# Graph network step on one core: split record write, clears and first loads on other engines, window maxima by two scans

## What was changed

In the first block the last 12 of the 48 encoder transfers are issued behind the record write, and that write is made in two transfers, of 112 partitions and of 13. In `message_rows`, VectorE normalizes tiles 0 to 17 and ScalarE tiles 18 to 24 (before, they took turns); ScalarE issues the loads of the second unit of the first four groups; GpSimd clears the last 3 of the row buffers' 260 columns (VectorE cleared 4) and the two `rcb` buffers, and waits for its clears before its first scatter; VectorE clears `agg` behind the 110 groups, where GpSimd did so at the block's start. In `attention`, the maxima of a batch are found by two scans over 8 heads of 9 places each, one forwards and one backwards, with a penalty where the window changes, instead of comparing all 8 units with all 9 places.

```diff
@@ -17,6 +17,7 @@
 NPAD = NT * P
 E = 50000
 EP, EJ = 125, 400
+EW = EP // 16 * 16
 G = 4
 GE = G * P
 NG = (E + NT * (GE - 1)) // GE
@@ -360,16 +361,22 @@
                          zero[:].rearrange("p q r -> p (q r)")).then_inc(s_tail, 16)
             sp.wait_ge(s_zero, 1)
             sp.wait_ge(s_split, 1)
-            for q in range(G):
+
+            def encoder(q):
                 for i in range(3):
                     at = q * 32 + i * PF
                     for j in range(3):
                         sp.dma_start(ewz[at + 3 * j:at + 3 * j + 3, q, :], encb[0:3, i, :]).then_inc(s_out, 16)
                     sp.dma_start(ewz[at + 9:at + 10, q, :], encb[3:4, i, :]).then_inc(s_out, 16)
+
+            for q in range(G - 1):
+                encoder(q)
             sp.wait_ge(s_of, 5)
             sp.wait_ge(s_rec, 1)
-            sp.dma_start(tab1[0:E].rearrange("(p j) r -> p j r", p=EP), rec1[:EP]).then_inc(s_tail, 16)
-            sp.wait_ge(s_tail, 48)
+            for lo, hi in ((0, EW), (EW, EP)):
+                sp.dma_start(tab1[lo * EJ:hi * EJ].rearrange("(p j) r -> p j r", j=EJ), rec1[lo:hi]).then_inc(s_tail, 16)
+            encoder(G - 1)
+            sp.wait_ge(s_tail, 64)
             sp.wait_ge(s_out, 16 * 12 * G)
 
 
@@ -473,7 +480,7 @@
 
     H8 = H
     RO, RL, ES, SR = 4, 7, 8, 3 * BG
-    RS, late, AHEAD = RO + RL, E0 // 2, 3
+    RS, late, AHEAD, OWN = RO + RL, E0 // 2, 3, 18
     (home, starti), (nhome, nbucket), (hgb, gb) = starts, buckets, gbs
     sorted1 = a.sb("sorted1", [P, SR, G * 8])
     et = [a.sb(f"et{s}", [P, ET], BF16) for s in range(ES)]
@@ -497,8 +504,8 @@
      s_line, s_seg, s_back, s_isend, s_cnt, s_penn, s_clear, s_lines) = (a.sem(m) for m in (
          "chain", "ix", "hot", "turned", "hott", "eth", "mm", "rw", "id", "go", "fields", "rcb", "rct", "place", "prep",
          "line", "seg", "back", "isend", "cnt", "penn", "clear", "lines"))
-    s_shift, s_n, s_agg, s_here, s_sum, s_took, s_bias = (
-        a.sem(m) for m in ("shift", "n", "agg", "here", "sum", "took", "bias"))
+    s_shift, s_n, s_agg, s_here, s_sum, s_took, s_bias, s_blank = (
+        a.sem(m) for m in ("shift", "n", "agg", "here", "sum", "took", "bias", "blank"))
     s_rows = [a.sem(f"rows{s}") for s in range(RS)]
     s_tile, s_free = [a.sem(f"tile{s}") for s in range(8)], [a.sem(f"free{s}") for s in range(RS)]
     s_store, s_segst = [a.sem(f"store{s}") for s in range(ES)], [a.sem(f"segst{s}") for s in range(2)]
@@ -514,6 +521,11 @@
     def landed(eng):
         for s in range(RS):
             eng.wait_ge(s_free[s], 16 * G * ((NUG - s + RS - 1) // RS))
+
+    def load_unit(queue, g, u):
+        at = queue.value_load(starti[0:1, g * GU + u:g * GU + u + 1], min_val=0, max_val=E)
+        queue.dma_start(sorted1[:, g % SR, u * UQ * 8:(u + 1) * UQ * 8],
+                        tab1[bass.ds(at, UE), :].rearrange("(p q) r -> p (q r)", p=P)).then_inc(s_tile[g % 8], 16)
 
     with nc.Block() as block:
 
@@ -525,10 +537,8 @@
                     sp.wait_ge(s_id, g - SR + 1)
                 if g >= 8:
                     sp.wait_ge(s_tile[g % 8], 16 * GU * (g // 8))
-                for u in range(GU):
-                    at = sp.value_load(starti[0:1, g * GU + u:g * GU + u + 1], min_val=0, max_val=E)
-                    sp.dma_start(sorted1[:, g % SR, u * UQ * 8:(u + 1) * UQ * 8],
-                                 tab1[bass.ds(at, UE), :].rearrange("(p q) r -> p (q r)", p=P)).then_inc(s_tile[g % 8], 16)
+                for u in range(GU if g >= BG else 1):
+                    load_unit(sp, g, u)
 
             def store(g):
                 sp.wait_ge(s_eth, g + 1)
@@ -645,7 +655,7 @@
 
             def own_rows():
                 V.tensor_tensor(shift[:], mean[:], scale[:], ALU.mult).then_inc(s_shift, 1)
-                for i in range(0, NT, 2):
+                for i in range(OWN):
                     V.tensor_scalar(n[:, i, :], x[:, i, :], mean[:, i:i + 1], scale[:, i:i + 1], ALU.add, ALU.mult).then_inc(s_n, 1)
 
             def homes(g):
@@ -669,10 +679,6 @@
                 V.tensor_tensor(x[:, i, :], x[:, i, :], wts["bi"][:], ALU.add).then_inc(s_bias, 1)
 
             own_rows()
-            for s in range(RS):
-                link(V.memset(rw[s][:, :, C:RW], 0.0))
-            for s in range(2):
-                V.memset(rcb[s][:], 0.0).then_inc(s_clear, 1)
             link(V.memset(same[:], 0.0))
             link(V.tensor_scalar(spot[:, 0:1], cst["ip"][:], float(ZROW), None, ALU.add))
             link(V.tensor_scalar(spot[:, 1:2], spot[:, 0:1], -1.0, None, ALU.mult))
@@ -692,6 +698,7 @@
                     segments(t)
                 if g % BG == 3 or g == NUG - 1:
                     counts(t)
+            V.memset(agg[:], 0.0).then_inc(s_agg, 1)
             dve.wait_ge(s_agg, 1)
             homes(0)
             for g in range(NG):
@@ -831,8 +838,10 @@
                     act.wait_ge(s_cnt, t)
                 S.copy(isend[:, 0:w], p_end[:, 0:w]).then_inc(s_isend, 1)
 
+            for g in range(BG):
+                load_unit(act, g, GU - 1)
             act.wait_ge(s_shift, 1)
-            for i in range(1, NT, 2):
+            for i in range(OWN, NT):
                 S.activation(n[:, i, :], x[:, i, :], ACT.Identity, bias=shift[:, i:i + 1],
                              scale=scale[:, i:i + 1]).then_inc(s_n, 1)
             replicate(0)
@@ -851,7 +860,11 @@
 
         @block.gpsimd
         def _(pool):
-            nc.gpsimd.memset(agg[:], 0.0).then_inc(s_agg, 1)
+            for s in range(2):
+                nc.gpsimd.memset(rcb[s][:], 0.0).then_inc(s_clear, 1)
+            for s in range(RS):
+                nc.gpsimd.memset(rw[s][:, :, C + 1:RW], 0.0).then_inc(s_blank, 1)
+            pool.wait_ge(s_blank, RS)
             for g in range(NUG):
                 pool.wait_ge(s_ix, g // BG + 1)
                 pool.wait_ge(s_id, g + 1)
@@ -2045,8 +2058,9 @@
     RS, SE, TS = 12, 10, 4
     two = range(2)
     LAG = 7
-    ids, apart = a.sb("ids", [P, NB * BU + 1]), [a.sb(f"apart{s}", [P, BU, BU + 1], BF16) for s in two]
-    tops, spread = a.sb("tops", [P, BU + 1, H], BF16), a.sb("spread", [P, BU, H, BU + 1], BF16)
+    BK = BU + 1
+    ids, turns = a.sb("ids", [P, NU + 1]), a.sb("turns", [P, H * BK + 1], BF16)
+    tops, ahead = (a.sb(m, [P, H, BK], BF16) for m in ("tops", "ahead"))
     hz = [a.sb(f"hz{s}", [P, ET], BF16) for s in range(SE)]
     seg = [a.sb(f"seg{s}", [P, 2, P], BF16) for s in two]
     hot = [a.sb(f"hot{s}", [P, G, P]) for s in two]
@@ -2055,7 +2069,7 @@
     al = [a.sb(f"al{s}", [P, BC, H]) for s in two]
     run, back = a.sb("run", [P, P]), a.sb("back", [P, P], BF16)
     cand = a.sb("cand", [P, BC, H])
-    ntop = [a.sb(f"ntop{s}", [P, BU, H], BF16) for s in two]
+    ntop = [a.sb(f"ntop{s}", [P, H, BK], BF16) for s in two]
     fall = [a.sb(f"fall{s}", [P, H]) for s in two]
     total = [a.sb(f"total{s}", [P, HW])[:] for s in two] + [lent[:, 0:HW] for lent in spare]
     ex = [a.sb(f"ex{s}", [P, BC, H]) for s in two]
@@ -2171,7 +2185,7 @@
                 for g in groups(t):
                     for q in range(G):
                         c = g % BG * G + q
-                        last = T.matmul(a_edge[:, c * H:(c + 1) * H], hott_of(g, q), ntop[t % 2][:, g % BG * GU + q // UQ, :],
+                        last = T.matmul(a_edge[:, c * H:(c + 1) * H], hott_of(g, q), ntop[t % 2][:, :, g % BG * GU + q // UQ + 1],
                                         start=True, stop=True)
                 last.then_inc(s_edge, 1)
 
@@ -2317,18 +2331,22 @@
             def maxima(t):
                 gs = groups(t)
                 n, w = len(gs) * GU, len(gs) * G
-                past, known = ids[:, t * BU:t * BU + n + 1], ids[:, t * BU + 1:t * BU + n + 1]
-                link(V.tensor_tensor(apart[0][:, 0:n, 0:n + 1], bc(past, 1, n), bc(known, 2, n + 1), ALU.is_equal))
-                link(V.tensor_scalar(apart[1][:, 0:n, 0:n + 1], apart[0][:, 0:n, 0:n + 1], -1.0, 2.0 * BIG, ALU.add, ALU.mult))
+                top, of = ntop[t % 2], turns[:, 0:H * BK].rearrange("p (h k) -> p h k", k=BK)
+                link(V.tensor_scalar(of[:, :, 1:n + 1], bc(keep[:, t * BU:t * BU + n], 1, H), -1.0, 2.0 * BIG, ALU.add, ALU.mult))
+                if n < BU:
+                    link(V.memset(of[:, :, n + 1], -2.0 * BIG))
                 dve.wait_ge(s_top, t + 1)
                 link(V.tensor_tensor(cand[:, 0:w], a_top[:, 0:w * H].rearrange("p (c h) -> p c h", h=H),
                                      bc(penn[:, t * BC:t * BC + w], 2, H), ALU.add))
-                link(V.tensor_reduce(tops[:, 1:n + 1, :], cand[:, 0:w].rearrange("p (u q) h -> p u h q", q=UQ), AX, ALU.max))
-                link(V.tensor_tensor(spread[:, 0:n, :, 0:n + 1], bc(tops[:, 0:n + 1, :].rearrange("p i h -> p h i"), 1, n),
-                                     bc(apart[1][:, 0:n, 0:n + 1], 2, H), ALU.add))
```

(15 more changed lines are left out.)

## The program it belongs to

```python
def _L0_gnn_ref(x, edge_row, edge_col, edge_val, weight, learnable_diag, bias):
    gathered = edge_val[:, None] * x[edge_col]
    e1 = jax.ops.segment_sum(gathered, edge_row, num_segments=N_NODES)
    e2 = e1 * (learnable_diag + 1.0)
    e4 = x - e2
    out = e4 @ weight + bias
    return out
...
def _L1_gnn_ref(x, W, a_src, a_dst, edge_W, edge_b, bias, edge_attr, edge_index):
    h = (x @ W.T).reshape(n, H, D)
    h_src = h[src]
    h_dst = h[dst]
    alpha = jnp.einsum('ehd,hd->eh', h_src, a_src) + jnp.einsum('ehd,hd->eh', h_dst, a_dst)
    enc = jax.nn.relu(edge_attr @ edge_W.T + edge_b).reshape(-1, H, D)
    alpha = alpha + jnp.sum(enc * h_dst, axis=-1)
    alpha = jnp.where(alpha >= 0, alpha, 0.2 * alpha)
    amax = jax.ops.segment_max(alpha, dst, num_segments=n)
    ex = jnp.exp(alpha - amax[dst])
    denom = jax.ops.segment_sum(ex, dst, num_segments=n)
    attn = ex / jnp.maximum(denom[dst], 1e-10)
    out = jax.ops.segment_sum(h_src * attn[..., None], dst, num_segments=n)
    return out.reshape(n, H * D) + bias
```

## The kernel as it stood

| what | value |
|---|---|
| time, median of 3 runs | 2501.24 us (2499.61 to 2503.42) |
| the profiled execution, time | 2501.07 us |
| its span in the profile | 2499.3 us |
| VectorE busy over the span | 1681.0 us (67%) |
| TensorE matmul busy over the span | 1812.6 us (73%) |
| ScalarE busy over the span | 794.3 us (32%) |
| GpSimd busy over the span | 1162.2 us (46%) |
| from 1700 to 2100 us, in the attention: TensorE, GpSimd busy | 307.73 us, 296.43 us |
| VectorE has put the last field into the edge records | 62.19 us |
| last VectorE instruction of the first block ends | 76.06 us |
| first scatter of the message layer starts | 112.53 us |

### One profiled run, no edit

The page is one execution under the profiler, slowest core; times in us unless marked ns, Lnnn a source line. Parts: engine busy times, 40 slices in busy tenths (PEclk is TensorE's granted clock), DMA queues, the critical chain, the costliest instruction groups (busy, mean ns, idle before and its releaser), DMA issues. The chain is left out here.

```text
span 2499.3 us, 41288 instructions
## 1 busy us (share of the span) xinstructions
PE 1812.6 (73%) x11427; PEld 1381.4 (55%) x11427; DVE 1681.0 (67%) x3437; ACT 794.3 (32%) x1992; POOL 1162.2 (46%) x1096
## 2 busy tenths in 40 slices
PE   3266665665099987499974767777777776799598
PEld 1254554554077765399963555555555554344487
DVE  7555555555077768765549479999999998552543
ACT  7333333332000002033323634444444443233121
POOL 0277777777700000155530177777777771000243
PEclk9588777787599999599986889999999998899799
DMA  3255555554398851522234255555555552522353
GB/s 83 72 196 195 188 182 176 172 174 170 113 327 288 294 198 53 183 73 71 71 92 140 77 151 142 148 144 144 143 145 145 145 143 64 200 91 95 111 182 105
DMA packets 203734, 368.02 MB, mean 147 GB/s; under 512 B 63169, under 2 KB 111138, under 8 KB 203135
## 3 DMA queue, kind: packets, MB, share of 16 engines
q1 hardware_dynamic: 148618, 206.03, 25.0%
q0 software_dynamic: 54624, 159.35, 20.9%
q10 hardware_dynamic: 274, 0.00, 0.0%
HBM read 235.32 MB, written 130.87 MB: 147 GB/s over the span
## 5 line engine op out<-in xcount | busy, mean ns | idle before, releaser
L2106 POOL DMA_INDIRECT att_rows<-hdram,top_ix x440 | 510.1, 1159 | 265.6 <-issue 133.8
L861 POOL DMA_INDIRECT mtab<-first_w,msgs_ix x280 | 276.1, 986 | 85.3 <-issue 80.8
L1163 POOL IOTA route_column<- 128x50 f32 (+1 forms) x2 | 0.3, 170 | 569.9 <-ACTq L1159 569.9
L2187 PE MATMUL att_p_acc<-att_msg,att_hot 128*128 128x264 f32 x880 | 225.5, 401 | 20.8 <-DVE att_total L2359 13.3
L729 PE MATMUL msgs_p_m<-nodes_n,msgs_hott 128*128 x592 | 188.1, 473 | 47.3 <-issue 28.5
L2221 ACT ACTIVATE att_enc<-att_p_z 128x1024 f32<-128x1024 f32 x110 | 112.7, 1025 | 296.3 <-PE att_p_z L2127 296.3
L2187 PEld LDWEIGHTS att_p_acc<-att_msg,att_hot 128*128 128x128 f32 x880 | 162.5, 195 | 60.1 <-issue 33.4
L861 POOL DMA_INDIRECT mtab<-msgs_rw,msgs_ix x160 | 159.5, 997 | 69.3 <-issue 44.2
L627 DVE TENSOR_TENSOR first_w<-msgs_p_m,msgs_sorted 128x1024 f32<-128x1024 f32 x70 | 85.6, 1223 | 142.1 <-PE msgs_p_m L729 119.1
L729 PEld LDWEIGHTS msgs_p_m<-nodes_n,msgs_hott 128*128 128x128 f32 x592 | 133.6, 238 | 74.8 <-issue 54.0
L2136 PE MATMUL att_p_h<-heads_parts,att_hz 128*128 x1320 | 168.6, 279 | 0.3 <-DVE att_enc L2293 0.3
(11 more groups left out here) (406 smaller groups left out, 3881.4 us busy)
## 6 DMA issues: line engine op xcount, KB each, us to landing
first_w<-mtab SPq DMA_DIRECT2D x77, 520.0 KB, 4.6
etab<-msgs_et SPq DMA_DIRECT2D x110, 288.0 KB, 2.6
att_hz<-etab SPq DMA_DIRECT2D x110, 288.0 KB, 2.9
msgs_rw<-mtab SPq DMA_DIRECT2D x45, 520.0 KB, 4.6
htab<-hid_hr SPq DMA_DIRECT2D x12, 1024.0 KB, 4.3
first_w<-in_L_ffn_w SPq DMA_DIRECT2D x16, 512.0 KB, 5.0
ffn0x_w<-in_L_ffn_w SPq DMA_DIRECT2D x16, 512.0 KB
ffn_w<-in_L_ffn_Wd SPq DMA_DIRECT2D x8, 1024.0 KB, 10.5
```

Source lines behind the costliest of these rows:

```text
L861: nc.gpsimd.indirect_dma_start(mtab, bass.IndirectOffsetOnAxis(ap=ix[:, g, q:q + 1], axis=0), rw[g % RS][:, q, :], None).then_inc(s_free[g ...
L2106: nc.gpsimd.indirect_dma_start(rows[:, g % RS, q, :], None, hdram, bass.IndirectOffsetOnAxis(ap=ix1[:, g, q:q + 1], axis=0)).then_inc(s_ro ...
L2187: last = T.matmul(p_acc[u % 2][:, 0:HW], hot[g % 2][:, q, :], msg[g % 2][:, q, :], start=(r == 0), stop=(r == UQ - 1))
```

## Measured

Run time went down by 1.0%.

The changed kernel takes 2475.34 us (2474.71 to 2476.88, 4 runs) and the kernel before 2500.43 us: ratio 0.9899, 95% interval 0.9882 to 0.9916, a gain of 25.1 us. In a second comparison the ratio was 0.9888 (0.9872 to 0.9905). The forecast was 47 us.

What follows compares the result with a forecast made beforehand. The prediction took VectorE to bound the attention and the opening to lie on the whole kernel's path: 36 us (attention) + 8 (first block) + 3 (first scatter) = 47 us, 2501.24 to about 2454 us, range 2439 to 2472 us.

Steps and rivals of the forecast that it cites:

- 36 of them from the attention: Attention: about 1.5 us saved in each of 28 batches, 42 us in all, counted as 36 us after slack and TensorE waits.
- VectorE bounds it, so time taken off VectorE should come off the stage.: Attention: VectorE busy 383.51 us of 400, TensorE 307.73, GpSimd 296.43, so VectorE savings should shorten the stage.
- The scans would save 1.5 us a batch, 42 us.: Attention batches: 1176 + 737 + 200 ns removed, two scans of 0.3 us each added; 42 us over 28 batches.
- TensorE at 77% will show up as a new wait now and then.: Attention: with VectorE's slack of about 4%, occasional TensorE waits were to cut the gain from 42 to 36 us.
- The opening brings 8 + 3 = 11 us.: Opening: record write ahead of the last twelve encoder transfers gains 8 us; the first scatter comes about 3 us earlier besides.
- the sum of 8 us: First block: record write starts near 64 us instead of 71.87, block ends near 79 us; 8 us gained.
- 716 ns a tile beside GpSimd's clear, 18 tiles in 8 to 9 us without it.: Message block: 13 VectorE tiles took 9.31 us beside GpSimd's 5.44 us clear; without it, 18 tiles in about 8 to 9.
- The clear on VectorE is free where it was put.: Message layer: VectorE's clear of the sums falls where it waits for scatters to land, and costs nothing.

## Afterwards

### Why the prediction was wrong

The forecast was 47 us, 36 of them from the attention, and 25.1 us came. The main cause is this: in the attention of the kernel before, two engines were nearly level and the forecast saw one. GpSimd issues 440 gathers; each takes 1.16 us and is followed by 0.30 us in which it waits for nothing the profile shows, 643.9 us from first to last, in a stage of 682.9 us of which the last 39 us only finish what was gathered. VectorE needed about as long. When 33.2 us were taken off VectorE, the stage shortened by 12.1 us, and most of the rest became waits: 12.1 us more for the gathered rows and 5.8 us more for TensorE's destination product.

Point by point:

- *"VectorE bounds it, so time taken off VectorE should come off the stage."* This is the step that failed, in its second half. That VectorE set the end held: about 25 us more work on it cost 30.4 us, and with a quarter of the gathers replaced by a plain load the kernel before took 2504.19 us for 2503.59, no less. That time taken off it comes off the stage failed after 12 to 16 us, for then the row of gathers sets the end. The forecast read VectorE's 383.51 us of 400 against GpSimd's 296.43 and took the difference for room on GpSimd. But busy time leaves out the 0.30 us behind each gather; with it GpSimd was full as well. The profile had the sign: not one of the gathers waited for a free row buffer. With a quarter of the gathers replaced by a plain load, the same two scans brought 32.7 us.
- *The scans would save 1.5 us a batch, 42 us.* They saved 1.19 us a batch, 33.2 us of VectorE time. This term was 9 us too large. The scans themselves were sized rightly (0.3 us each forecast, 313 and 315 ns measured). Not counted were the reduction that now writes with a stride (285 to 433 ns), the fall (167 to 232 ns) and the copy (170 to 252 ns), together 0.30 us a batch.
- *TensorE at 77% will show up as a new wait now and then.* It did, 5.8 us more behind the destination product, at a granted clock of 0.95 of full speed instead of 1.00. But it did not set the end: with a third of that product's matmuls left out, the kernel took 2480.7 us, no less; VectorE's wait for the product fell by 6.8 us and its wait for the gathered rows grew by 8.4.
- *The opening brings 8 + 3 = 11 us.* This held: the message block started 9.2 us earlier and the first scatter 14.0 us earlier, and these changes alone made the kernel 11.7 us faster. The reason was half right. The forecast gave it all to the order of the transfers; with the record write in one transfer, the block started 4.3 us later, so 3.5 to 4.3 of the 9.2 us are the split. That the sum of 8 us came out close is in that part luck.
- *716 ns a tile beside GpSimd's clear, 18 tiles in 8 to 9 us without it.* That the clear costs VectorE time is shown: with it put back beside them, 18 tiles took 11.60 us instead of 6.41 us. But 716 ns is a mean that no tile took. In the kernel before one tile stood for 5.45 us, until the clear of 5.44 us had ended, and the other twelve took 0.40 us each, so the estimate of 8 to 9 us was too high.
- *The clear on VectorE is free where it was put.* Shown by the changed kernel's own timeline, below: it ends 49.5 us before the first reloaded sums arrive.

```profile
619.73 5.39 DVE L701 MEMSET agg_agg<- 128x6400 f32 x1 [1.28 <-issue]
674.66 0.23 DVE L663 TENSOR_SCALAR msgs_low<-msgs_rw,plan_bucket 128x4 f32<-128x4 f32 x1 [49.54 <-DMA msgs_rw<-mtab]
```

Why the attention shortened at all under a bound by GpSimd has two parts in the traces. VectorE had trailed: its last product started 3.9 us after the last gather had ended, and in the changed kernel it starts 2.7 us before that. And the gathers became 11 ns shorter in the mean, 4.8 us in all. Their length depends on what VectorE does beside them. In this stretch of the changed kernel's timeline two of the gathers start while VectorE multiplies two operands in SBUF (the message):

```profile
1615.77 0.96 POOL L2120 DMA_INDIRECT att_rows<-hdram,top_ix  x1 [0.30 <-issue]
...
1616.92 1.22 DVE L2363 TENSOR_TENSOR att_msg<-att_rows,att_ex 128x1024 f32<-128x1024 f32 x1
...
1617.03 1.94 POOL L2120 DMA_INDIRECT att_rows<-hdram,top_ix  x1 [0.30 <-issue]
...
1620.54 0.95 POOL L2120 DMA_INDIRECT att_rows<-hdram,top_ix  x1 [0.30 <-issue]
...
1621.48 1.23 DVE L2363 TENSOR_TENSOR att_msg<-att_rows,att_ex 128x1024 f32<-128x1024 f32 x1
1621.80 1.74 POOL L2120 DMA_INDIRECT att_rows<-hdram,top_ix  x1 [0.30 <-issue]
```

Between 1500 and 1980 us, the 89 gathers of the changed kernel that overlap a message multiplication by more than 0.1 us take 1.72 us in the mean, the other 237 take 0.96 us. Over the whole attention 91 of its 440 gathers took more than 1.3 us. Each of the 91 overlapped a message multiplication, and each ended 0.82 to 0.83 us after that multiplication had ended, whether it had begun 0.10 or 0.71 us into it: the gather stands until the multiplication is through. In the kernel before, 95 gathers took more than 1.3 us, 72 beside a message multiplication and 23 beside the addition over 576 elements, which also reads two operands in SBUF; those 23 ended 0.77 to 0.79 us after the addition. The change removed the additions, but the gathers moved against VectorE's instructions and 19 more of them met a message multiplication, so little of that time was gained: beyond 0.95 us each, the gathers over 1.3 us cost 83 us before and 81 us after. The Trainium skill (SBUF — State Buffer, Who interferes with whom) says that a VectorE instruction with two SBUF inputs contends with a GpSimd instruction that reads SBUF, for they share a port; the trace agrees for this pair, with 1.72 us for 0.96. The same section says that VectorE's tensor_scalar can take the pair it shares with GpSimd; the tile of 5.45 us beside GpSimd's clear, against 0.40 us behind it, agrees.

The same effect is behind most of the difference between kernels with the same attention code. One of them is a further step on the changed kernel, in which VectorE does the first window's columns in a wait of the first block. Their traces, in the order of the attention's length (first gather to start of the last addition):

| kernel | attention, us | mean gather, ns | gathers over 1.3 us |
|---|---|---|---|
| the changed kernel | 670.8 | 1148 | 91 |
| the kernel before with the two scans alone | 669.4 | 1145 | 88 |
| the changed kernel, second time | 668.6 | 1147 | 92 |
| the further step, second time | 667.6 | 1145 | 90 |
| the record write in one transfer | 665.8 | 1142 | 89 |
| the clear of the sums back on GpSimd | 662.7 | 1130 | 82 |
| the further step, first time | 658.1 | 1124 | 80 |

All of the gathers over 1.3 us overlapped a message multiplication. From the first row to the last, 24 ns times 440 gathers is 10.6 us of the 12.7, and beyond 0.95 us each the gathers over 1.3 us cost 81.5 us in the first and 70.7 us in the last. What decides how often a gather meets a message multiplication in a given run was not settled. Keeping the exponentials in PSUM, so that the message multiplication has only one operand in SBUF, would test the effect directly; no run did this.

### What to carry to other kernels

Before time is taken off the busiest engine of a stage, ask of each other engine whether it ever waits in that stage: count the fixed gaps between its instructions as its work (here 0.30 us behind each of 440 gathers), and look for a wait on a buffer, since an engine that never waits is full at 74% busy too. Two level engines make adding work cost in full and removing it pay little: 25 us more work on VectorE cost 30 us before the change, and 33 us less brought 12 to 16. A mean can hide a stop: 716 ns a tile was one tile of 5.45 us and twelve of 0.40 us. And an instruction that only rewrites a few elements with another stride can cost half as much again (285 to 433 ns), so the small neighbours of a rewritten step belong into the sum.

### What the runs showed of the hardware that was not expected

- A write of 1.6 MB from 125 partitions moved at 117 to 141 GB/s, with the 16 DMA engines busy to about a third of their time, and one of 112 partitions followed by one of 13 moved at 282 to 371 GB/s, with them busy to 0.89 and more. As one transfer it made the next block start 4.3 us later.
- GpSimd's gathers of 128 rows took 0.95 us at best and up to 1.96 us when they started beside a VectorE multiplication of two SBUF operands (1.22 us): they ended 0.82 to 0.83 us after it, whenever they had begun. Where GpSimd waited for that multiplication to end before each group, 330 gathers took 959 and 965 ns in the mean. The other way round, a VectorE tensor_scalar that began 0.14 us after GpSimd's clear took 5.45 us instead of 0.40.
- Delays in the opening did not all reach the attention: a first scatter 5.5 us later moved the first gather by 2.2 us only, and one 3.9 us later by 1.6 us, while one 4.9 us earlier came with a first gather 8.9 us earlier. Where the message layer makes that difference is open.
